# Magnitudes of a row tile spread over every second step of ScalarE's program in a graph-network kernel

## What was changed

Two magnitudes of tile 1 are put ahead of the loop. Inside it, step q of tile t runs the magnitude of part 2 or 3 of tile t + 1 at steps 0 and 2, and of part 0 or 1 of tile t + 2 at steps 4 and 6. The diagonal moves from step 7 to step 5, the last scaling from step 6 to step 7. Every other engine's program stays as it was, and so do the waits inside the functions: a tile's first magnitude still waits for the row mean of the tile before it, which VectorE makes after its tail of step 3.

```diff
             scale_part(0)
             act.wait_ge(s_const, 1)
             diagonal(0)
+            for h in range(PARTS // 2):
+                row_magnitudes(1, h)
             for t in range(TILES):
                 i, j = divmod(t, ROWS)
                 for q in range(CHUNKS):
...
                     heads(t, q)
                     if t + 1 < TILES:
-                        if q < PARTS:
-                            row_magnitudes(t + 1, q)
-                        if q == 6:
+                        if q in (0, 2):
+                            row_magnitudes(t + 1, 2 + q // 2)
+                        if q == 5:
+                            diagonal(t + 1)
+                        if q == 7:
                             scale_part(t + 1)
-                        if q == 7:
-                            diagonal(t + 1)
+                    if t + 2 < TILES and q in (4, 6):
+                        row_magnitudes(t + 2, q // 2 - 2)
```

## The computation

```python
for _ in range(3):                     # graph network: v, then u
    v = mlp(adj @ u, uv_weights)       # three 128x128 layers, leaky ReLU
    u = mlp(adj @ v, vu_weights)
x = layernorm(x + v)
x = layernorm(x + relu((inv_deg[:, None] * A_prime @ x) @ W.T + b))   # A_prime = a*adj with a changed diagonal
x = layernorm(x + x @ W_self.T + (adj @ x) @ W_neigh.T + b)
x = layernorm(x + filter2(relu(filter1(x))))      # four more products with adj
```

## Baseline

| what | before |
|---|---|
| time, median of 3 runs | 2181.68 us (2180.76 to 2181.76) |
| profiled execution's own time / its span | 2181.41 / 2179.6 us |
| TensorE matmul busy | 2123.2 us (97%) |
| VectorE busy | 1159.6 us (53%) |
| ScalarE busy | 476.2 us (22%) |
| granted TensorE clock, mean | 0.999 |

### Profiler output for the unedited kernel

How to read it: one execution, slowest core, us unless ns; L and a number is a source line. 1 busy time by engine, 2 the same in 40 slices (tenths; PEclk the granted TensorE clock), 3 DMA queues, 4 the chain that set the end, 5 groups by cost and what they waited for, 6 DMA issues and landing times.

```text
span 2179.6 us, 33757 instructions
## 1 busy us (share of the span) xinstructions
PE 2123.2 (97%) x13556; PEld 1189.2 (55%) x13556; DVE 1159.6 (53%) x2412; ACT 476.2 (22%) x874; POOL 47.6 (2%) x114
## 2 busy tenths in 40 slices
PE   5899999999999999999999999999999999999998
PEld 5788888865444444544444444454454444444444
DVE  7887777754434333433653674474353353344356
ACT  7877776622001101200210110010000000000000
POOL 0000000000000000000000000000000000000000
PEclk9999999999999999999999999999999999999999
DMA  9999998793662564576256456547626635746693
GB/s 339 364 335 306 295 289 281 249 329 131 252 251 104 207 236 177 194 258 257 86 207 249 150 218 248 197 171 269 262 110 233 265 158 213 262 181 232 251 368 133
DMA packets 114169, 507.58 MB, mean 233 GB/s; under 512 B 12768, under 2 KB 18272, under 8 KB 70112
## 3 DMA queue, kind: packets, MB, share of 16 engines
q1 hardware_dynamic: 112096, 499.14, 63.4%
q0 software_dynamic: 1920, 6.29, 0.9%
HBM read 434.08 MB, written 71.30 MB: 232 GB/s over the span
## 4 chain that ended last, share of the span: by engine, by line
PE 88%; DVE 7%; ACT 3%; issue 2%; ACTq 0%; POOL 0%; DVEq 0%; POOLq 0%
PE bank L1008 26%; PE bank L1010 26%; PE bank L1009 26%; PE bank L1019 3%; ACT ysum L563 2%; DVE blocks L729 2%; PE bank L1104 2%; PE bank L1089 2%; PE bank L1082 2%; DVE blocks L735 2%; ACT blocks L595 1%; PE bank L1137 1%; DVE y_part L769 0%; PE bank L1135 0%; PE bank L1133 0%
## 5 line engine op out<-in xcount | busy, mean ns | idle before, releaser
L1008 PE MATMUL bank<-blocks,x_parts 128*128 128x512 f16 (+1 forms) x3836 | 1181.5, 323 | 29.6 <-DVE blocks L735 29.5
L1009 PE MATMUL bank<-blocks,x_parts 128*128 128x512 f16 (+1 forms) x3836 | 1180.8, 323 | 0.0
L1010 PE MATMUL bank<-blocks,x_parts 128*128 128x512 f16 (+1 forms) x3836 | 1180.1, 323 | 0.0
L769 DVE SCALAR_TENSOR_TENSOR y_part<-bank,x_undo,y_part 128x512 f32<-128x512 f32 x545 | 408.5, 749 | 721.0 <-PE bank L1010 721.0
L1008 PEld LDWEIGHTS bank<-blocks,x_parts 128*128 128x128 f16 x3836 | 375.8, 98 | 335.3 <-DVE blocks L735 35.9
L1009 PEld LDWEIGHTS bank<-blocks,x_parts 128*128 128x128 f16 x3836 | 375.9, 98 | 297.6 <-issue 21.9
L1010 PEld LDWEIGHTS bank<-blocks,x_parts 128*128 128x128 f16 x3836 | 375.9, 98 | 292.2
L649 ACT ACTIVATE x_parts<-x_f,x_scale 128x512 f16<-128x512 f32 x80 | 57.7, 722 | 670.3 <-DVE x_scale L712 670.3
L735 DVE TENSOR_TENSOR blocks<-bank,blocks 128x512 f16<-128x512 f32 x256 | 170.5, 684 | 45.0 <-ACT blocks L595 44.6
L1019 PE MATMUL bank<-ident,blocks 128*128 128x128 f32 x1024 | 158.8, 279 | 18.1 <-DVE blocks L729 17.9
L595 ACT ACTIVATE blocks<-bank 128x512 f16<-128x512 f32 x256 | 149.4, 600 | 35.8 <-PE bank L1019 35.1
(11 more groups left out here) (86 smaller groups left out, 780.4 us busy)
## 6 DMA issues: line engine op xcount, KB each, us to landing
blocks<-adjT SPq DMA_DIRECT2D x343, 1024.0 KB, 4.8
blocks<-adj SPq DMA_DIRECT2D x128, 512.0 KB, 5.8
adjT<-blocks SPq DMA_DIRECT2D x256, 256.0 KB, 5.2
x_f<-x POOLq DMA_DIRECT2D x16, 256.0 KB, 5.1
x<-x_f POOLq DMA_DIRECT2D x8, 256.0 KB, 3.7
result<-x_f SPq DMA_DIRECT2D x8, 256.0 KB, 4.5
mat<-mats SPq DMA_DIRECT2D x1, 704.0 KB, 12.5
vec<-rowvecs SPq DMA_DIRECT2D x1, 256.0 KB, 5.4
```

The costliest lines, as they stand in the source:

```text
L769: nc.vector.scalar_tensor_tensor(y_part[:, i, :], src, x_undo[:, s % 2, c:c + 1], y_part[:, i, :], ALU.mult, ALU.add).then_inc(s_evict, 1)
L1008: nc.tensor.matmul(to, x_parts[:, s % 2, k, 0, :], head, start=start, stop=False)
L1009: nc.tensor.matmul(to, x_parts[:, s % 2, k, 0, :], tail, start=False, stop=False)
L1010: return nc.tensor.matmul(to, x_parts[:, s % 2, k, 1, :], head, start=False, stop=stop)
```

## Measured

Change in run time: -0.32%.

| what | before | after |
|---|---|---|
| time, median of 7 runs | 2181.68 us (2180.59 to 2182.27) | 2174.36 us (2173.66 to 2174.59) |
| ratio of after to before, 95% interval | | 0.9968 [0.9956, 0.9979] |
| profiled execution's own time / its span | 2181.41 / 2179.6 us | 2174.44 / 2172.6 us |
| TensorE matmul busy | 2123.2 us | 2120.1 us |
| ScalarE busy | 476.2 us | 477.0 us |

A forecast was written before the change was run, and what follows sets the result against it. TensorE, busy 97% of the span, was taken as the bound, with only its first-pass idle time to win. Gains of 8 us over seven chunks and 1 us at the start gave 2181.7 - 9 = 2172.7 us, range 2164 to 2179.

The forecast's parts named there:

- The main cause: Behind the wait for new x's scale: two magnitudes per tile move into idle time, up to 2 x 1.05 us per wait.
- The size per chunk: Per group of four tiles, TensorE gains 1.1 us of the magnitudes moved into the wait of new x; 7 x 1.1 = 8 us.
- TensorE's idle time of 24.3 us: First pass, 45.8 to 434.0 us: all the change can win; 22.7 us are waits for tails made from ScalarE's head copy.
- The start: At the 6.97 us wait for the scale of x: two magnitudes fit in, winning 1 us of 2.1.
- VectorE's load: In the first tiles: VectorE is nearly full, so the start wins 1 us of 2.1.
- The way to the slower side: Step 4's magnitude waits for VectorE's row mean; heads come 0.2 us late in 31 tiles, 2188 us; slower 0.07.

The follow-up runs named there:

- packed: Kernel after the change, with magnitudes at steps 0 and 1 in place of 0 and 2, and 4 and 5 in place of 4 and 6; 2183.50 us, ratio 1.0012.

## Looking back

### Why the prediction was right, and which of its terms were off

**The main cause, as forecast: work moved from behind a wait into it.** Among other work ScalarE runs heads (its copies of a transposed block, which VectorE and TensorE need next) and magnitudes (its sums over a quarter of a later row tile). Four row tiles are a chunk, and in the second tile of each of seven chunks ScalarE stands still until new x has its scale, 22.6 us in all. Before the change four magnitudes of about 1.05 us lay between the heads right behind that wait. The change puts two of the four in front of the wait, which falls to 8.6 us. With this move alone, everything else as before, the kernel took 2175.6 us against 2180.9 (0.9975 [0.9966, 0.9985]), and the stretch from the scaling of new x to the next layer 1 (the first of a chunk's three small layers, where ScalarE takes up TensorE's result) took 32.35 us in the first chunk, as after the whole change. With everything of the change but this move the kernel took 2180.0 us, hardly to be told from before, and that stretch 33.64 us, as before. So about 5.5 of the 6.8 us that the first pass over the matrix won come from two magnitudes per chunk.

The reason is ScalarE's program order: in these profiles no head passes a wait or a magnitude that stands in front of it. In the profiles of both kernels the head follows the scaling of new x by 0.63 us (92.76 to 93.39 us before, 91.70 to 92.33 after). The Trainium skill, page "Trainium Architecture — The Big Picture", section "Inside one NeuronCore", says that each engine has an instruction stream of its own and that engines meet only through semaphores. The trace agrees, as far as these two places show it.

**The size per chunk: 1.1 us in each of seven was too even.** That sum gave 8 us; the profile shows 1.6, 1.5, 1.3, 1.0, 0.6, 0.3 and 0.0, together 6.2. The term took the same gain from each chunk, but the matmuls that a step brings grow from chunk to chunk: in the stretch behind the wait, before the change, from 379 in the first to 532 in the sixth, and TensorE's busy share of it from 94% (31.55 of 33.64 us) to 97% (39.31 of 40.68 us). In the last stretch it was busy for 32.76 of 33.60 us (97.5%) and waited 0.8 us for VectorE's tails before the change and after it: there the late heads held nothing up. That the fuller TensorE is why the gain falls is argued from these rows; no run varied it.

The prediction also took TensorE's idle time of 24.3 us, from 45.8 to 434 us, as all that could be won, 22.7 us of it waits for tails. Those 22.7 us are the waits from 30 to 435 us; from 45.8 to 434 us they are 20.6. And idle time was no strict bound, as the last section shows.

**The start: 1 us forecast, 0.65 measured, and mostly for another reason.** Two magnitudes did go in front of the wait for the first scale of x, which fell from 7.0 to 1.2 us; 3.45 us of the difference are now a wait of the first of them for its part of `adj` to arrive. But with the last scaling of a tile and its diagonal put back to steps 6 and 7, 0.54 of the 0.65 us were gone again, so with the two magnitudes in the wait and those two places as before, the start won only 0.11 us. The prediction gave VectorE's load as what holds the term down; from 30 to 40 us VectorE was busy for 9.93 of 10 us before and 9.97 after, but ScalarE for 10.00 in both, so the rows do not tell which of them was the limit.

**The way to the slower side did not come.** It said that the magnitude at step 4 would wait for VectorE's row mean of the tile before, and so delay heads by 0.2 us in each of 31 tiles, to 2188 us. That wait is there, but eleven times, 1.1 us put down to the row mean and 4.4 us under "issue". One of the latter shows what it is: the magnitude starts at 40.41 us, right after the row mean of 40.18 us (0.15 long). When only the two magnitudes at the scale of new x were moved, no magnitude waited for VectorE between 30 and 435 us, and yet in every chunk the stretch from the scaling of new x to the next layer 1 took the same time to 0.01 us. In those stretches the wait cost nothing that shows.

**What the prediction did not see: the steps 4 and 6 matter as such.** With the same magnitudes at steps 0, 1, 4 and 5 the waits for the scale of new x were filled as well, and yet the kernel took 2183.5 us, more than before the change. The one at step 5 of a chunk's first tile then lies right behind the wait for layer 1, and the trip from layer 1 to layer 2 took 5.56 in place of 4.86 us. With that one alone moved on to step 6 it took 4.86 us again and the kernel 2179.1 us. My idea that two magnitudes in succession are covered by TensorE's transposing ahead was wrong. In the first two chunks the kernel with that one moved on still needs 33.85 and 35.02 us from the scaling of new x to the next layer 1, as long as before the change (33.64 and 34.99) and not 32.35 and 33.88: there it is not enough that two magnitudes run inside the wait, it also matters where the other magnitudes stand. From the fourth chunk on it takes the same time there as the kernel after. The cause of the 5 us by which its first pass is longer, 1.6 of them at the start, stays open.

### What to carry to other kernels

In an engine that runs its program in order, look for the places where it stands still for another engine, and ask what stands right behind them: work that nobody needs soon belongs in front of such a wait, where it runs in idle time, and the work that others wait for belongs right behind it. Filling the wait is not all: with the optional work bunched where it then stands, the kernel was slower than before (2183.5 us against 2180.9). Price such a move wait by wait and chunk by chunk: behind the scale of new x the gain fell from 1.3 us in the first chunk to nothing in the seventh, while moving one activation of 1.05 us by one step behind layer 1 was worth 0.7 us in each of six chunks.

### What was unexpected in the hardware's numbers

TensorE's idle time was no strict bound of the gain: over the seven stretches behind the wait its idle time fell from 10.3 to 7.6 us, and its busy time, with the same matmuls, from 247.88 to 245.05 us. So about half of the 5.5 us came out of time that the profile had shown as busy (the profile models the ends of matmuls, so a busy TensorE need not be at its full pace).

In the kernel with the magnitudes at steps 0, 1, 4 and 5 the granted clock fell at the start. Windows of that run:

```profile
20.00:22.00 2.00, 0.00 (x0) 0.00 (x0) 0.52 (x4) 0.00 (x0) 0.41 (x1) 0.95 1.02 408
22.00:23.00 1.00, 0.00 (x0) 0.00 (x0) 0.18 (x2) 0.75 (x2) 0.00 (x0) 0.50 1.05 418
...
25.00:26.00 1.00, 1.00 (x11) 1.00 (x9) 1.00 (x3) 1.00 (x3) 0.00 (x0) 0.50 1.04 342
26.00:30.00 4.00, 3.83 (x37) 3.38 (x36) 3.58 (x8) 3.90 (x8) 0.00 (x0) 0.67 1.16 299
```

TensorE had nothing to do from 18.3 to 24.6 us; the clock went to 0.50, the level of 1.2 GHz, stayed there when work came back, and read 1.00 again from 29 us on. What that cost cannot be read from the kernel with the one magnitude moved on, although its start took the same 54.53 us with the clock at 1.00 throughout, since its matmuls were no faster. Two neighbours with the clock at 0.50, packed:

```profile
24.74 0.31 PE L1014 MATMUL bank<-blocks,x_parts 128*128 128x128 f16 x1
24.84 0.31 PE L1012 MATMUL bank<-blocks,x_parts 128*128 128x128 f16 x1
```

The same with the clock at 1.00, the one magnitude moved on, and later in that run:

```profile
22.84 0.31 PE L1013 MATMUL bank<-blocks,x_parts 128*128 128x128 f16 x1
22.95 0.31 PE L1014 MATMUL bank<-blocks,x_parts 128*128 128x128 f16 x1
...
37.59 0.22 PE L1015 MATMUL bank<-blocks,x_parts 128*128 128x128 f16 x1
37.65 0.22 PE L1013 MATMUL bank<-blocks,x_parts 128*128 128x128 f16 x1
```

At first the matmuls start about 0.11 us apart in both runs, from 29 us on 0.056 us apart in both. The kernels before and after the change show the same slow pace at 24 us with the clock at 1.00. So at the start the clock column alone does not tell TensorE's pace; the distance of its matmuls does. Why the two differ there stays open.
